# Work moved from VectorE to ScalarE and POOL in three stages of a four-part transformer kernel

**Trace summary.** How to read it: one execution, slowest core, us unless ns; L and a number is a source line. 1 busy time by engine, 2 the same in 40 slices (tenths; PEclk the granted TensorE clock), 3 DMA queues, 4 the chain that set the end, 5 groups by cost and what they waited for, 6 DMA issues and landing times. The chain is left out here.

```text
span 4296.2 us, 89341 instructions
## 1 busy us (share of the span) xinstructions
PE 3651.6 (85%) x30924; PEld 3110.9 (72%) x30924; DVE 2763.7 (64%) x7058; ACT 2594.0 (60%) x6648; POOL 1493.2 (35%) x1622
## 2 busy tenths in 40 slices
PE   5988888888888873755999999999999985977988
PEld 4777777777777761334888888888888875977978
DVE  4676777767776755784555555565555545678854
ACT  4666666666666643553666666666666652477765
POOL 3555555555555540001333333333333330000000
PEclk8999999999999986897999999999999996999999
DMA  2010001000010001141000100010001003432333
GB/s 68 16 36 26 26 26 38 26 26 26 28 36 26 21 21 64 39 153 66 26 26 31 33 26 26 27 37 26 26 26 35 24 17 131 156 104 86 121 101 96
DMA packets 178704, 209.23 MB, mean 49 GB/s; under 512 B 13153, under 2 KB 151137, under 8 KB 178274
## 3 DMA queue, kind: packets, MB, share of 16 engines
q1 hardware_dynamic: 178274, 203.68, 14.7%
HBM read 133.37 MB, written 70.25 MB: 47 GB/s over the span
## 5 line engine op out<-in xcount | busy, mean ns | idle before, releaser
L1096 POOL TENSOR_TENSOR a_probs<-a_exps,a_inv_sums 128x512 f32<-128x512 f32 x512 | 535.4, 1046 | 802.9 <-DVE a_inv_sums L1069 798.4
L661 POOL TENSOR_TENSOR a_probs<-a_exps,a_inv_sums 128x512 f32<-128x512 f32 x512 | 538.5, 1052 | 568.6 <-DVE a_inv_sums L634 567.7
L506 ACT ACTIVATE a_exps<-a_scores_masked,a_minus_max 128x256 f32<-128x256 f32 x1024 | 514.5, 506 | 297.1 <-DVE a_minus_max L615 296.0
L974 ACT ACTIVATE a_exps<-a_ps_scores,a_minus_max 128x256 f32<-128x256 f32 x1024 | 480.1, 479 | 182.2 <-DVE a_minus_max L1052 182.2
L615 DVE CUSTOM_DVE_ANT_0 a_scores_masked<-a_ps_scores,a_minus_mask 128x256 f32<-128x256 f32 x1024 | 390.9, 419 | 151.2 <-PE a_ps_scores L406 125.4
L960 ACT COPY a_pT<-a_ps_pT 128x512 f32<-128x512 f32 x512 | 301.8, 589 | 291.5 <-PE a_ps_pT L915 287.0
L492 ACT COPY a_pT<-a_ps_pT 128x512 f32<-128x512 f32 x512 | 296.9, 580 | 243.7 <-PE a_ps_pT L441 243.4
L441 PE MATMUL a_ps_pT<-c_ident,a_probs 128*128 128x128 f32 x2048 | 341.5, 291 | 111.9 <-POOL a_probs L661 68.5
L441 PEld LDWEIGHTS a_ps_pT<-c_ident,a_probs 128*128 128x128 f32 x2048 | 230.7, 146 | 197.2 <-POOL a_probs L661 110.0
L915 PE MATMUL a_ps_pT<-c_ident,a_probs 128*128 128x128 f32 x2048 | 323.1, 280 | 34.5 <-ACT a_pT L960 34.4
L1052 DVE TENSOR_REDUCE a_minus_max<-a_ps_scores 128x2 f32<-128x512 f32 x512 | 344.2, 676 | 4.3 <-PE a_ps_scores L880 3.0
(11 more groups left out here) (328 smaller groups left out, 12406.2 us busy)
## 6 DMA issues: line engine op xcount, KB each, us to landing
a_ctx<-in_ctx SPq DMA_DIRECT2D x64, 256.0 KB, 3.2
x<-a_x_new SPq DMA_DIRECT2D x64, 256.0 KB, 2.1
xn<-a_xn_new SPq DMA_DIRECT2D x64, 256.0 KB, 2.2
f1u_xT_hi<-xT_dram SPq DMA_DIRECT2D x64, 256.0 KB, 2.6
f1u_xT_lo<-xT_dram SPq DMA_DIRECT2D x64, 256.0 KB, 2.9
a_x<-in_x SPq DMA_DIRECT2D x32, 256.0 KB, 3.8
a_x_res<-in_x SPq DMA_DIRECT2D x32, 256.0 KB, 3.0
f0u_xn<-xn SPq DMA_DIRECT2D x16, 512.0 KB, 3.7
```

The costliest lines, as they stand in the source:

```text
L506: nc.scalar.activation(exps[:, s % EB, qt, :], scores_masked[:, s % MB, qt, :], ACT.Exp, bias=minus_max[:, s % SB, qt:qt + 1], scale=-1.0, ...
L661: nc.gpsimd.tensor_tensor(probs[:, r % PB], exps[:, r % EB], inv_sums[:, r % SB, :].unsqueeze(2).broadcast_to([P, TT, S]), ALU.mult).then_ ...
L974: nc.scalar.activation(exps[:, s % EB, qt, :], ps_scores[s % SC][:, qt, :], ACT.Exp, bias=minus_max[:, s % SB, qt:qt + 1], scale=1.0, accu ...
L1096: nc.gpsimd.tensor_tensor(probs[:, r % PB], exps[:, r % EB], inv_sums[:, r % SB, :].unsqueeze(2).broadcast_to([P, TT, S]), ALU.mult).then_ ...
```

**Starting point.**

| what | value |
|---|---|
| device time of the profiled execution | 4297.95 us, span 4296.2 us |
| busy over the span | PE 85%, DVE 64%, ACT 60%, POOL 35% |
| 860 to 1600 us (part 1) | PE busy 631.54 us of 740, DVE 509.54, ACT 454.15, POOL 417.23, clock 0.93 |
| 1700 to 1850 us (part 2, gate and up) | PE 102.91 us of 150, DVE 120.78, ACT 80.38, POOL 0; clock 0.80 to 0.89 |
| part 2, two updates of the running maximum | at 1701.66 and 1712.58 us, and the one before at 1691.31 us |
| part 2, ScalarE per chunk beside the activations | cast 1044 ns, copy 1011 ns |
| part 2, down, by batch | VectorE 1014 + 685 + 692 ns; starts of the scaling at 1900.89, 1903.15 and 1905.50 us |
| part 4, 768-wide maximum on VectorE | 942 ns |
| 4150 to 4250 us (part 4, last product) | PE 90.08 us of 100, DVE 50.62, ACT 61.50, clock 1.00 |
| last product, ScalarE | quantising 936 ns, high half 817 ns; VectorE low half 957 ns; matmuls start every 0.12 us |

**Task.**

```python
# part 1: attention over ctx, 16 heads of 16, with its own layer norms and feed-forward (FF = 1024)
z = softmax(qh @ kh.T / 4 + mask) @ vh            # q from layernorm(x), k and v from ctx
x5 = layernorm(z @ Wd, g1, be1) + q
y = layernorm(relu(x5 @ W1 + b1) @ W2 + b2 + x5, g2, be2)
x = x + tanh(g_xattn[0]) * y
# part 2: gated feed-forward with 8-bit fake quantisation, hidden width 704
xq = fake_quant(layernorm(x))                     # one scale, from the maximum over all of it
h = fake_quant(silu(xq @ gate.T) * (xq @ up.T))   # again one scale over all of it
x = x + tanh(g_ffn[0]) * (h @ down.T)
# part 3: attention, 16 heads of 64
# part 4: gated feed-forward with 16-bit fake quantisation, hidden width 768
o = qdq(qdq(gate * sigmoid(gate)) * up)           # one scale over all of it
x = x + tanh(g_ffn[1]) * (o @ down.T)
```

**Modification.** In part 1 the four normalisings go from VectorE (subtract, multiply) to ScalarE (`rstd * x + shift`), and POOL makes `shift` with two more small operations. They are placed later in the step table, and part of POOL's list moves by a step. In part 2 every third tile of the gated product is scaled out of PSUM by ScalarE and multiplied by POOL; silu has four buffers and not two; the maximum is taken over three tiles at once; the loops are unrolled. In the down product the residual is added one batch later. In part 4 a tile is quantised after the high half of the tile ahead, not before it.

```diff
-    LN_X, LN_O, LN_Y, LN_OUT = (1, 2), (7, 8), (6, 10), (13, 14)
-    MUL_G1, ADD_BE1, ADD_XN, MUL_G2, ADD_BE2, ADD_B2 = 8, 9, 10, 11, 12, 13
+    LN_X, LN_O, LN_Y, LN_OUT = (12, 13, 13), (7, 8, 8), (6, 7, 7), (13, 14, 14)
+    MUL_G2, MUL_G1, ADD_BE1, ADD_XN, ADD_BE2, ADD_B2, MAXIMUM = 8, 9, 10, 11, 12, 15, 15
...
+                def normalize(b, off, n, dst, src, ready):              # ScalarE
+                    act.wait_ge(shift_done[n], b.at(off)(1, 1))
+                    for tt in range(TT):
+                        nc.scalar.activation(dst[:, tt, :], src[:, tt, :], ACT.Identity, bias=shift[:, n, tt:tt + 1],
+                                             scale=rstd[:, n, tt:tt + 1]).then_inc(ready, 1)
...
-                def normalize(b, off, n, dst, src, ready):              # VectorE
-
-                    dve.wait_ge(rstd_done[n], b.at(off)(1, 1))
-                    for tt in range(TT):
-                        nc.vector.tensor_scalar(dst[:, tt, :], src[:, tt, :], mean_var[:, n, tt, 0:1],
-                                                rstd[:, n, tt:tt + 1], ALU.subtract, ALU.mult).then_inc(ready, 1)
-                    dve.wait_ge(ready, b.at(off)(TT, TT))
...
                     nc.gpsimd.tensor_tensor(rstd[:, n, :], var_eps[:, n, :], minus_half[:], ALU.pow).then_inc(rstd_done[n], 1)
+                    pool.wait_ge(rstd_done[n], b.at(off)(1, 1))
+                    nc.gpsimd.tensor_tensor(mean_rstd[:, n, :], mean_var[:, n, :, 0], rstd[:, n, :], ALU.mult).then_inc(mean_rstd_done[n], 1)
+                    pool.wait_ge(mean_rstd_done[n], b.at(off)(1, 1))
+                    nc.gpsimd.tensor_tensor(shift[:, n, :], zeros[:], mean_rstd[:, n, :], ALU.subtract).then_inc(shift_done[n], 1)
...
-            silu = ti.sb("silu", [P, 2, CH])
+            silu = ti.sb("silu", [P, SR, CH])                           # SR = 4
+            by_pool = lambda k: k % 3 == 2
...
+                            if by_pool(k):
+                                act.wait_ge(up_full, k + 1)
+                                nc.scalar.activation(h[:, j, tok(n)], ps_u[j % 3][:], ACT.Copy, bias=0.0,
+                                                     scale=out_scale["up"][:, j:j + 1]).then_inc(up_copied, 1)
...
+                        nc.gpsimd.tensor_tensor(h[:, j, tok(n)], h[:, j, tok(n)], silu[:, k % SR, :], ALU.mult).then_inc(h_pool_done, 1)
...
+                        nc.vector.tensor_reduce(tile_max[:, n % 2, half:half + 1], h[:, 3 * half:3 * half + 3, tok(n)], axis=AX.XY,
+                                                op=ALU.max, apply_absolute_value=True).then_inc(tile_max_done, 1)
...
                     quantize(0)
+                    quantize(1)
                     for m in range(NT):
-                        if m + 1 < NT:
-                            quantize(m + 1)
                         act.wait_ge(o16_done, m + 1)
                         if m >= 2:
                             act.wait_ge(full, m - 1)
                         nc.scalar.copy(o_hi[:, m % 2], o16[:, m % 2]).then_inc(o_hi_done, 1)
+                        if 1 <= m < NT - 1:
+                            quantize(m + 1)
```

More of the change, by code:

```diff
@@ L321, in wait_for_bank @@
                             break
-                    pe.wait_ge(done[users[j]], b.at(off - back)(1, 1))
+                    if users[j] == "O":
+                        pe.wait_ge(x5_normal, b.at(off - back)(TT, TT))
+                    else:
+                        pe.wait_ge(done[users[j]], b.at(off - back)(1, 1))
                 def transposes(out, src):
@@ L478, in outlet, with background @@
                         nc.scalar.copy(x5T[0][:, :, :], whole(m)).then_inc(hi[m], 1)
+                def normalize(b, off, n, dst, src, ready):
[3 more added lines that the diff above has]
+                                             scale=rstd[:, n, tt:tt + 1]).then_inc(ready, 1)
+                def background(b, s):
+                    if s == LN_Y[2] and b.on(-2):
+                        normalize(b, -2, 2, y, y, y_normal)
+                    if s == LN_O[2] and b.on(-1):
+                        act.wait_ge(full["X5"], b.at(-1)(1, 0))
+                        act.wait_ge(x5_b2_done, b.at(-1)(1, 0))
+                        normalize(b, -1, 1, x5, ps_misc[bank_of["O"]][:, :].rearrange("p (t d) -> p t d", d=D), x5_normal)
+                    if s == LN_X[2] and b.on(2):
+                        act.wait_ge(full["XT"], b.at(-1)(1, 1))
+                        act.wait_ge(x5_done, b.at(-1)(1, 1))
+                        normalize(b, 2, 0, xn[:, b.batch(2) % 3], x[:, b.par(2)], xn_done)
+                    if s == LN_OUT[2] and b.on(-2):
+                        par = b.par(-2)
+                        act.wait_ge(xn_stored[par], b.alternate(-2)(0))
+                        act.wait_ge(absmax_step, b.at(-4)(2, 1))
+                        normalize(b, -2, 3, xn_new[:, par], x_new[:, par], xn_new_normal)
                 def body(b):
@@ L484, in body @@
                                 outlet(b, m, off)
+                        exists, r = step(b, s - 6)
+                        if exists and r % HPT == HPT - 1:
+                            z, off = r // HPT, -1 if s < 6 else 0
+                            act.wait_ge(z_full, b.at(off)(ZT, z + 1))
+                            if z == 0:
+                                act.wait_ge(full["O"], b.at(off)(1, 0))
+                            nc.scalar.copy(zT[0][:, z, :], ps_z[:, 0:S]).then_inc(z_hi_done, 1)
                         exists, r = step(b, s - 3)
@@ L492, in body @@
                             nc.scalar.copy(pT[:, z % ZB, :, place, :], ps_pT[:].rearrange("p k q c -> p k (q c)")).then_inc(pT_done, 1)
[L493 to L500, removed]
                         if b.on(0):
@@ L571, in background @@
                         statistics(b, -1, 1, ps_misc[bank_of["O"]][:, :].rearrange("p (t d) -> p t d", d=D))
[L572 to L585, removed]
+                    if s == LN_X[0] and b.on(2):
+                        dve.wait_ge(x_loaded[b.par(2)], b.alternate(2)(16))
+                        statistics(b, 2, 0, x[:, b.par(2)])
                     if s == LN_OUT[0] and b.on(-2):
@@ L655, in body @@
                     for s in range(STEPS):
+                        for n, off, slots in ((0, 2, LN_X), (1, -1, LN_O), (2, -2, LN_Y), (3, -2, LN_OUT)):
+                            if s == slots[1] and b.on(off):
+                                inverse_deviation(b, off, n)
                         exists, r = step(b, s - 1)
@@ L663, in body @@
                                                     ALU.mult).then_inc(probs_done, 1)
-                        for n, off, slots in ((0, 1, LN_X), (1, -1, LN_O), (2, -2, LN_Y), (3, -2, LN_OUT)):
-                            if s == slots[0] and b.on(off):
-                                inverse_deviation(b, off, n)
+                        if s == MUL_G2 and b.on(-2):
+                            pool.wait_ge(y_normal, b.at(-2)(TT, TT))
+                            nc.gpsimd.tensor_tensor(y[:], y[:], row("g2"), ALU.mult).then_inc(y_step, 1)
                         if s == MUL_G1 and b.on(-1):
@@ L1275, in _ @@
                 def _(sp):
[L1276 to L1288, removed]
+                    for n in range(NC):
+                        if n >= 1:
+                            sp.wait_ge(x8_done, n)
+                        sp.dma_start(xn[:], tiles[n]).then_inc(xn_loaded, 16)
                 @block.tensor
                 def _(pe):
[L1292 to L1295, removed]
+                    for n in range(-1, NC):
+                        if n + 1 < NC:
+                            pe.wait_ge(xb_done, n + 2)
+                            if n >= 0:
+                                pe.wait_ge(xT_done, n + 1)
                             for d in range(DT):
@@ L1299, in body @@
                             last.then_inc(xT_full, 1)
[L1300 to L1309, removed]
@@ L1311, in _ @@
-                    run_bodies(pe, body, -1, 0, NC)
+                        if n < 0:
+                            continue
+                        pe.wait_ge(xT_done, n + 1)
+                        for j in range(IT):
+                            k = IT * n + j
+                            if k >= 3:
+                                pe.wait_ge(silu_done, k - 2)
+                                if by_pool(k):
+                                    pe.wait_ge(up_copied, pool_tiles(k - 3))
+                                else:
+                                    pe.wait_ge(h_dve_done, dve_tiles(k - 3))
+                            for name, bank, full in (("gate", ps_g, gate_full), ("up", ps_u, up_full)):
+                                for d in range(DT):
+                                    last = nc.tensor.matmul(bank[j % 3][:], wT[name][:, d, j * P:(j + 1) * P], xT[:, n % 2, d, :],
+                                                            start=d == 0, stop=d == DT - 1)
```

(119 more changed lines are left out.)

124 lines of the change are left out of this document (56 added, 68 removed).

**After the run.** Run time went down by 2.7%.

The kernel after takes 4180.82 us (median of four runs, 4176.7 to 4183.32) against 4296.26 us of before on the same chip: a ratio of 0.9734 with a 95% interval of 0.9717 to 0.9752. The profiled execution spans 4178.1 us, 118.1 us less than before. Executions of one kernel differ by up to 18 us (4287.1 to 4304.6 us in ten of before), so a stage difference of a few us is not shown by them.

The account below looks back on a forecast made before the run. VectorE was to bound the first feed-forward part, TensorE the last product; in attention TensorE, with the largest share, waited for others. 4302 minus 40, 40 and 26 made about 4196 us; predicted 4200, 8 in 10 between 4145 and 4260.

Parts of the forecast that it names:

- 40, 40 and 26 us: Forecast savings in the first attention stage, the first feed-forward part and the last product, in that order.
- Part 1, the step that failed: First attention stage: taking normalisings off VectorE returns most of TensorE's 50.1 us wait, about 40 us over 32 batches.
- The forecast loss to ScalarE's longer list: First attention stage: something of the regained wait is lost to ScalarE's longer queue; no separate size given.
- Part 2, mis-sized: First feed-forward part: VectorE's 2.1 us less work and four silu buffers give a period about 8.2 us, 40 us less.
- The prediction's 7.5 us for ScalarE's list: First feed-forward part: ScalarE's copies, activations and casts take about 7.5 us in all per 512 tokens.
- Down and last product: Down: VectorE's 2.38 us in a 2.30 us period, no gain. Last: TensorE sets about 2.25 us a tile, 26 us less.
- The strongest way to slower: First attention stage: ScalarE's eight normalisings, about 3.3 us a batch, lengthen all 32 batches; 4341 us; slower given 0.05.

**Why the prediction came out near, and where its steps failed.**

The prediction was 4200 us with 4145 to 4260; 4180.8 us were measured, 115 us less than before. Its terms were 40, 40 and 26 us; the two traces show 38.7, 54.8 and 28.3 us, less 3.7 us that the untouched and the down stages took more. The main cause of the measured gain is a better order of each engine's list, more than the moved work. In part 2 the casts placed between the tiles of a chunk are worth 33.0 us, and the products shared with POOL 16.5. In the last product, 28.3 us came from the order alone: quantising behind the high half and not ahead of it is the only edit there. In part 1 the moved normalisings are worth some 10 to 15 us of the 38.7. There the two things that free TensorE, an addition and a maximum taken out of the way of what it waits for, were shown in the kernel before, and not by putting them back in the kernel after.

**Part 1, the step that failed.** The prediction said that VectorE's relief from normalising would bring back most of TensorE's wait for the low half of the hidden layer (50.1 us between 300 and 1500 us), and so about 40 us. The wait did go and 38.7 us came, but relief is not what freed it. With all four normalisings put back on VectorE and the new order kept, 23.4 us of the gain stayed and the wait was down to 4.5 us. In the kernel before, two things were moved to step 15 of the table and nothing else: POOL's addition of b2 (from 13) and VectorE's maximum over the last output (from 14). Part 1 then ended 77.6 us earlier in the profile, and the kernel was 67.1 us shorter by the medians; with the addition alone the figures are 18.2 and 14.3 us. The prediction named the long normalising in front of the low half, and not the 0.69 us maximum behind it, nor the POOL addition that made it longer and held the probabilities up. The mean of that normalising fell from 1166 to 716 ns once the addition was moved.

That part 1 gave nearly the forecast 40 us is luck. By the runs it is made of three parts that the prediction did not have: 77.6 us from the two moves, 54.2 us lost by all else that is new in part 1 (the rest of the new order and POOL's two more operations) with the normalisings still on VectorE, and 15.3 us from moving those (by the medians some 67, 43 and 10). The 54.2 us is the distance from the kernel before with the two moves to the new order with all normalising on VectorE. In the latter TensorE waits 20.8 us, where it had no such wait, for POOL's addition of the normalised x, which the new table has at step 11 and not 10, and 44.5 us and not 26.9 for the normalising of x5. How the 54.2 us divide was not tried. The parts are the steps of the normalisings, ScalarE's copy of z ahead of the transposed probabilities, POOL's inverse deviation ahead of the probabilities, and POOL's two more operations. The description ahead of the change has the normalisings placed later in the table; the diff does not. Those of x and y are done five and three steps earlier than before (x in the body ahead), those of x5 and of the last output at their old steps.

**What the moved normalising is worth.** With the last output's alone put back on VectorE the kernel took 4160.2 us, less than the change's 4180.8, and part 1 ended 21.5 us earlier. So three of the moves gain 36.8 us over keeping all on VectorE and the fourth loses 21.5: on ScalarE it takes 1.09 us at step 14, right ahead of the high half of the hidden layer, for which VectorE then waits 107.6 us and not 54.0. The forecast loss to ScalarE's longer list is real but smaller than the waits suggest. TensorE's waits for the copy of the transposed probabilities went from 28.0 to 98.4 us, yet they are 59.5 us with no normalising on ScalarE, and 74.5 us in the kernel before with only the two moves: 31.5 us of the rise, or more, come without the moved work.

**Part 2, mis-sized.** The prediction had 8.2 us a chunk and 40 us; it is 6.82 us and 54.8. Two errors. VectorE's durations sum to 7.37 us a chunk (4 times 743 ns, 2 times 1744, 750 and 160), but neighbours overlap and they fit into 6.82 us; and 0.8 us were left for waits that are not there. The prediction's 7.5 us for ScalarE's list would have been over the measured period, too. The larger misreading is what the gain consists of. The prediction put it on the products given away and on the silu buffers; with all products back on VectorE only 16.5 us of the 54.8 were lost, while with the rounding, widening and copy back at the chunk's border 33.0 us were lost. There the three engines waited in turn, 1.52, 1.77 and 2.75 us, and the clock of TensorE fell to its lower level after the wait. The idle time of 38.9 us ahead of silu was in the rows and should have been priced by itself. If the two losses add up, 5.3 us remain; which of the silu buffers, the three-tile maxima and the unrolled loops gave them was not tried.

**Down and last product, right.** No gain was forecast for the down product, since VectorE's work (1.014, 0.685 and 0.692 us, which is 2.39 and not 2.38) filled its 2.30 us period, and it changed by 1.3 us. For the last product the prediction had TensorE's 18 matmuls as the new limit, 2.25 us a tile; it is 2.15 us with all in step, 18 times 0.12 us without a gap, and 2.21 on the average.

**The strongest way to slower** was ScalarE's normalisings, priced at 3.3 us a batch, lengthening every batch. On ScalarE the eight take 4.6 us (596, 589, 586 and 550 ns, two of each), so the price was too low, but a body became 1.57 us shorter all the same.

**What to carry to other kernels.**

When an engine with a list in fixed order holds another up, look first at what stands ahead of the awaited operation and is needed late: moving a 1.27 us addition and a 0.69 us maximum by two steps and one gave 67.1 us by the medians, where the new place of 256 normalisings was worth some 10 to 15. At a chunk's border, follow the waits through all engines before counting work: casts placed between the tiles gave 33.0 us where the shared work gave 16.5. A joined change is worth taking apart, since one of its parts cost 21.5 us and the rest of its new order in part 1 some 43 to 54.

**What the runs showed that was not expected.**

VectorE's normalising (`tensor_scalar`, 128x256 float32 in SBUF) took 405 to 415 ns in all 64 of its uses in part 1 when the last output's alone was put back on VectorE, its POOL neighbours having moved. In the kernel before, the first half of an output begins 0.15 us behind the start of POOL's addition of b2, the second 0.1 us behind that of POOL's probabilities, and the two take 2.32 us together, 1.28 and 1.12 by their medians; each ends about 0.15 us after the POOL instruction does. With the addition moved the pair took 1.36 us: one half still runs beside the probabilities. The scaling of the same output, with two inputs in SBUF, took 1414 ns beside POOL's probabilities and 748 ns, by its median, in the new order. The Trainium skill, page "SBUF — State Buffer", section "Who interferes with whom", says that VectorE and POOL share one pair of SBUF ports. A VectorE instruction contends with a POOL instruction that reads SBUF when it has two inputs in SBUF, and with POOL when it runs in a 2-port mode, as `tensor_scalar` can; the one that comes second is blocked until the first is done. The trace agrees that both kinds take longer behind a POOL instruction, 1124 to 1282 ns against 411, and 1414 against 748; that the normalising ends only 0.15 us after it, less than its own 411 ns, the rule alone does not explain.

The granted clock fell with waits of one to three microseconds. Gate and up had 0.83 before with the waits at the border, 1.00 without them, and 0.87 when only the casts were put back at the border. In part 1 less waiting did not always mean a higher clock: with the addition of b2 alone moved, TensorE waited 137.8 us between 300 and 1500 us and not 157.8, and yet spent 170.7 us of that stretch at the lower clock and not 126.3. With the maximum moved too it was 92.2 us. Why the first of the two moves lowered the clock stays open; it is a reason why its gain of 18.2 us and the pair's of 77.6 us in the profiles do not scale with the waits that they removed.
